# Edge network of a graph kernel: both groups' segment sums in one PSUM bank, constants in the other

## The edit

The window sums of both groups go to one PSUM bank (`sg[0]`, 64 columns each). The other bank holds, through the edge network, the slot counts that the one-hot of the window is compared with (`iota`) and the gate's vector (`gate_w2_now`), both read from SBUF before. One copy puts the vector there; the slot counts are written there at the start of each round. TensorE now starts a group only after the window of the group before it has been added, and VectorE issues each window's addition right after the gate column of the next group's first quad, ahead of the one-hots of the adjacency blocks; before, it stood behind them, behind the gate's product and behind the addition of the next quad. The second layer keeps its own slot counts in SBUF.

```diff
+CONSTANT_COPIES = 1
...
-        iota, gate_w2_now = iota_now[:, :], gate_w2[:, :]
+        fixed = sg[1][:, :]
+        iota, gate_w2_now = fixed[:, 0:WINDOW], fixed[:, WINDOW:WINDOW + D]
+        sums = [sg[0][:, WINDOW * g:WINDOW * (g + 1)] for g in range(GROUPS_PER_ITER)]
...
+        s_spread = sem("constants_in_psum")
...
-                    if s % 2 == 0 and not first:
-                        pe.wait_ge(s_acc, GROUPS_PER_ITER * (n - 1) + s // 2 + 1)
+                    if s % 2 == 0 and not (first and s == 0):
+                        pe.wait_ge(s_acc, GROUPS_PER_ITER * n + s // 2)
                     for t in range(QUAD):
-                        op = nc.tensor.matmul(sg[s // 2][0:ACC_ROWS, 0:WINDOW], msg[s % 2][:, t, :],
+                        op = nc.tensor.matmul(sums[s // 2][0:ACC_ROWS, :], msg[s % 2][:, t, :],
                                               hot[s % 2][:, t, :], start=(s % 2 == 0 and t == 0),
                                               stop=(s % 2 == 1 and t == QUAD - 1))
...
-                dve.wait_ge(s_sum, sums)
-                v.tensor_tensor(window, window, sg[g][0:rows, 0:WINDOW], ALU.add).then_inc(s_done, 1)
+                dve.wait_ge(s_sum, value)
+                v.tensor_tensor(window, window, sums[g][0:rows, :], ALU.add).then_inc(s_done, 1)
...
+            v.tensor_copy(gate_w2_now, gate_w2[:, :]).then_inc(s_spread, 1)
+            dve.wait_ge(s_spread, CONSTANT_COPIES)
...
                 for s in range(QUADS_PER_ITER):
                     gate(it, n, s, not (first and s < 2))
+                    if s == 0 and not first:
+                        window_sum(it - 1, n - 1, 1, False)
+                    if s == 2:
+                        window_sum(it, n, 0, first)
                     if build:
                         spread_sides(s, build[1])
...
                         add(it + 1, n + 1, s + 2 - QUADS_PER_ITER)
-                    if s == 0 and not first:
-                        window_sum(it - 1, n - 1, 1, False)
-                    if s == 2:
-                        window_sum(it, n, 0, first)
```

More of the change, by code:

```diff
@@ L1542, in _, with add_window @@
             new_source(CHUNKS - 1, (CHUNKS - 1) % 2)
-            def add_window(it, n, g, rows, first, s_sum, sums, s_done):
+            def add_window(it, n, g, rows, first, s_sum, value, s_done):
                 start = dve.value_load(base_i[0:1, bass.ds(it * GROUPS_PER_ITER + g, 1)], min_val=0, max_val=NODES)
```

## The computation

```python
def _L0_gnn_ref(x, edge_index, edge_attr, mW1, mb1, mW2, mb2, gW1, gb1, gW2, gb2, uW1, ...):
    src, dst = (edge_index[0], edge_index[1])
    edge_input = jnp.concatenate([x[src], edge_attr], axis=-1)        # 96 + 32 features
    messages = _gelu(edge_input @ mW1 + mb1) @ mW2 + mb2
    gates = jax.nn.sigmoid(_gelu(edge_input @ gW1 + gb1) @ gW2 + gb2)  # gW2: 96 x 1
    aggregated = jax.ops.segment_sum(messages * gates, dst, num_segments=x.shape[0])
    ...
# the second layer: two graph convolutions over the same edges
    out = jax.ops.segment_sum(norm[:, None] * h[row], col, num_segments=n)
```

## The kernel as it stood

| what | value |
|---|---|
| time, median of 3 runs | 11115.72 us (11096.37 to 11138.34) |
| the profiled execution: its own time / its span | 11122.52 us / 11120.7 us |
| granted TensorE clock, mean over the span | 0.856 |
| busy: TensorE / VectorE / ScalarE / GpSimd | 75% / 47% / 26% / 59% |
| stretch 3000 to 4200 us: TensorE / VectorE / ScalarE / GpSimd busy | 813.77 / 793.91 / 606.81 / 660.57 us |
| the same stretch: TensorE clock, DMA share, GB/s | 0.85, 0.57, 166 |

### Its profile

One profiled execution on the slowest core, in us unless ns is written; L12 is line 12 of the kernel. 1 busy time (PEld: TensorE's weight loads), 2 busy tenths in 40 slices (PEclk: granted clock), 3 DMA queues, 4 the chain that ended last, 5 costly groups with the idle time before them and its releaser, 6 DMA issues.

```text
span 11120.7 us, 142907 instructions
## 1 busy us (share of the span) xinstructions
PE 8288.0 (75%) x34304; PEld 4583.2 (41%) x34304; DVE 5272.0 (47%) x16329; ACT 2920.2 (26%) x6512; POOL 6505.9 (59%) x6616
## 2 busy tenths in 40 slices
PE   5566666666666666666666898888884888889886
PEld 4344444444444444444443343444343334334343
DVE  5566666666666666666661323322223232323223
ACT  4355555555555455545530000000000000000000
POOL 4655555555555555555556666666665666666663
PEclk8688888888888888888867999999995999999997
DMA  4255555555555555555544776677664677667666
GB/s 153 78 161 169 166 165 168 166 169 169 169 168 164 163 165 169 163 164 168 165 146 152 255 266 249 251 254 252 247 241 131 232 260 257 248 235 268 238 249 218
DMA packets 1279506, 2188.64 MB, mean 197 GB/s; under 512 B 304704, under 2 KB 1074641, under 8 KB 1207425
## 3 DMA queue, kind: packets, MB, share of 16 engines
q10 hardware_dynamic: 81728, 1014.65, 24.0%
q1 hardware_dynamic: 939632, 698.97, 21.3%
q0 software_dynamic: 258000, 473.55, 15.0%
HBM read 1611.56 MB, written 575.00 MB: 197 GB/s over the span
## 4 chain that ended last, share of the span: by engine, by line
PE 56%; another core or an unknown queue 14%; issue 13%; ACT 8%; DVE 2%; POOL 1%; DVEq 1%; DMA 1%; ACTq 0%; SPq 0%; POOLq 0%
PE bd L1180 32%; PE bd L1076 11%; PE sg L1167 5%; ACT blocks L1306 3%; PE sg L1095 2%; PE pb L1065 2%; ACT msg L1298 2%; PE pa L1065 2%; ACT hid L1285 2%; ACT buf_h L1291 1%; POOL hid L973 1%; DVE one_hot_src L1638 1%; POOL feat_in L973 1%; PE sg L1137 0%
## 5 line engine op out<-in xcount | busy, mean ns | idle before, releaser
L928 POOL DMA_INDIRECT hid<-src_table,src_ids x3127 | 3025.0, 967 | 2412.3 <-ACT msg L1298 1418.1
L1180 PE MATMUL bd<-ring,table_sb 128*96 128x504 f32 x7840 | 3643.9, 616 | 326.6 <-issue 323.7
L1076 PE MATMUL bd<-one_hot_dst,one_hot_src 128*128 128x343 bf16 x8640 | 1839.2, 359 | 1588.3 <-ACT blocks L1306 1434.7
L973 POOL DMA_INDIRECT hid<-conv_table,hid x2028 | 1994.1, 983 | 1069.1 <-issue 616.8
L1180 PEld LDWEIGHTS bd<-ring,table_sb 128*96 128x96 f32 x7840 | 1308.2, 171 | 2388.2 <-issue 2388.2
L1076 PEld LDWEIGHTS bd<-one_hot_dst,one_hot_src 128*128 128x128 bf16 x8640 | 884.7, 110 | 2433.3 <-issue 1925.0
L1306 ACT ACTIVATE blocks<-bd 128x686 f32<-128x686 f32 x1440 | 1148.4, 797 | 2459.7 <-remote 1584.3
L973 POOL DMA_INDIRECT feat_in<-conv_table,hid x1344 | 1303.2, 970 | 724.1 <-issue 504.2
L1638 DVE TENSOR_SCALAR one_hot_src<-iota_lo,side_now 128x128 bf16<-128x128 bf16 x4320 | 1127.5, 326 | 0.0
L1902 DVE TENSOR_TENSOR acc<-acc,sg 96x64 f32 x424 | 92.5, 218 | 2001.1 <-remote 1237.2
L1298 ACT ACTIVATE msg<-hid,msg 128x96 f32<-128x96 f32 x3136 | 905.4, 362 | 128.8 <-DVE msg L1622 73.0
(11 more groups left out here) (225 smaller groups left out, 6713.4 us busy)
## 6 DMA issues: line engine op xcount, KB each, us to landing
ring<-adjacency ACTq DMA_DIRECT2D x560, 1764.0 KB
adjacency<-blocks SPq DMA_DIRECT2D x720, 686.0 KB
attr<-in_attr SPq DMA_DIRECT2D x392, 128.0 KB
hid<-src_table,src_ids POOLq DMA_INDIRECT x3127
hid<-conv_table,hid POOLq DMA_INDIRECT x2028
feat_in<-conv_table,hid POOLq DMA_INDIRECT x1344
conv_table<-table_sb SPq DMA_DIRECT2D x28, 336.0 KB, 2.4
feat_half<-feat_keep SPq DMA_DIRECT2D x56, 168.0 KB
```

Source lines behind the costliest of these rows:

```text
L928: pool.indirect_dma_start(out=hid[s][:, t, :], out_offset=None, in_=src_rows, in_offset=bass.IndirectOffsetOnAxis(ap=src_ids[s // 2][:, j: ...
L973: pool.indirect_dma_start(out=conv_g[j][slot][:, t, :], out_offset=None, in_=conv_rows[l], in_offset=bass.IndirectOffsetOnAxis(ap=conv_ids ...
L1076: op = nc.tensor.matmul(bd[:, 512 * h:512 * h + HALF_Z], y[:, k, :], z[:, Z_PAD * h:Z_PAD * h + HALF_Z], start=(k == 0), stop=(k == 2))
L1180: op = nc.tensor.matmul(side_ps[w].rearrange("r (q z) -> r q z", q=UNIT_QUADS), table_sb[:, D * k:D * (k + 1)], ring[slot][:, :, QUAD_FANS ...
```

## Forecast, written ahead of the run

The prediction took the adjacency blocks' store, with the filling of the halves, to set the edge network's pace. With PSUM operands mostly hidden, the window sum at 0 to 15 us and the wait free, it forecast no change: 11,112 us, range 11,055 to 11,165.

## On the chip

New time over old: 1.0064, so slower.

The change made the kernel slower: 11169.27 us (median of 11 runs) against 11102.51 us, a ratio of 1.0064 with a 95% interval of 1.0046 to 1.0081. The prediction was 11,112 us, and no change.

A forecast was written before the change was run, and what follows sets the result against it.

The forecast's parts named there:

- the window sum costs 0 to 15 us: Edge network, VectorE: moving the 213 ns window sum ahead of the one-hots adds 0 to 15 us, not the full 83 us.
- nothing for the shared bank with its wait and constants: Edge network: the shared bank's wait is free; PSUM operands add at most 24 us of VectorE time, mostly inside its waits.
- VectorE waits in between: Edge network: VectorE waits between the window sum's new place and the next comparison, leaving 0 to 15 us of 83 us.
- The segment sum was released long before: Edge network: the group the moved window sum adds was released a block copy and a tanh earlier.
- The stricter wait costs nothing: Shared bank: the sum follows the gate column at once, while ScalarE weighs four tiles at 362 ns before TensorE starts.
- At most 15 ns for a PSUM operand: VectorE's gate product and slot comparison, one operand from PSUM: at most 15 ns difference each, 24 us of VectorE time.
- The blocks' store sets the pace: Edge network: the adjacency blocks' store, with filling the halves, sets the pace; ScalarE waits 257.7 us for it in 800 us.
- The rival that was priced at 66 us: GpSimd's gathers: contention with VectorE's double SBUF reads costs 66 us; removing it gives about 11,050 us; faster had chance 0.17.

## Review

### Why the prediction was wrong

**The outcome and its cause.** The kernel became slower by 0.64% (1.0046 to 1.0081), on a later chip by 0.43% (1.0027 to 1.0060). Two parts of the change cost time, each by itself. The new place of the window sums on VectorE, behind the gate columns of quads 0 and 2 and ahead of the adjacency one-hots, took 1.0018 (1.0002 to 1.0034) alone. The shared bank with TensorE's stricter wait and the constants in PSUM, the window sums in their old place, took 1.0032 (1.0016 to 1.0048). Together they are the change. With the constants put back into SBUF and all else changed, the kernel took 1.0035 (1.0018 to 1.0051), so place, bank and wait cost time without the constants too. How much of the second part is the bank, the wait or the constants is not shown, as their differences lie within the intervals.

**The steps that failed: "the window sum costs 0 to 15 us", and nothing for the shared bank with its wait and constants.** The first priced the move by the operation's 213 ns and took the same time back ahead of the next comparison. The move alone took 18 us (2 to 38), and what it moved was not mainly the operation. In front of it stand the load of the window's start into a register, address arithmetic and two register waits, 0.8 us of VectorE's sequencer per window sum. Before, they had mostly run under an addition of 0.95 us. Behind a gate column of 0.17 us they show, and VectorE's idle time ahead of the window sum went from 89 to 440 us in 4,800 us: register work from 62 to 258 us, waiting for the segment sum from 19 to 165 us. By the medians this term is the smaller part of the miss. The rest, by subtraction 0.25% with the later measurement (1.0043 against 1.0018, just clear of the two intervals) and 0.46% with the first, falls on the bank, its wait and the constants. The sum had the wait at nothing and the constants at 24 us of VectorE's time, mostly hidden.

**"VectorE waits in between" was right for most of it, and not for enough.** Its waits for the tanh fell by 274 us, against 351 us of new idle time. The next waits behind the new place are those at the gate columns of quads 1 and 3. In the kernel before VectorE waited at 245 of about 343 of them, 575 us in all; where it doesn't wait, a delay is passed on. TensorE's weight loads waited 320 us for the one-hots (38 us before). But this wait doesn't follow the time: the weight loads waited 261 us for the one-hots with the move alone (1.0018), 113 us with the move and an older window to add (1.0016), and 228 us in a kernel that was faster than before (0.9961). So it isn't shown to be the path of the loss.

**"The segment sum was released long before" was wrong too.** It stood on the order of the operations and the end of TensorE's records. The signal comes later: in 58 of 341 cases over 1 us behind the gate column, up to 6 us. With the same place and an older window to add, this wait was gone (156 us with the move alone), and the kernel still took 1.0016 (1.0001 to 1.0030). With the window's start read early, the register work was nearly gone (32 in place of 258 us) and the wait left (197 us): 1.0010 (0.9995 to 1.0025). Each edit removed its own part of the idle time, 173 and 186 us of 430, and neither changed the time by more than the intervals. So neither is shown to be the cost of the move.

**What stays open.** With the window sums behind the gate columns of quads 1 and 3, the idle time ahead of them was larger still (464 us) and the kernel was faster than before, 0.9961 (0.9942 to 0.9979). On the same chip the move behind quads 0 and 2 had taken 1.0018 (1.0002 to 1.0034). So it matters which quads bear the delay. In their old place, one quad later, they gave 0.9991 (0.9973 to 1.0008), so the age of the sum alone isn't the reason. One lead that was not tested: the next gate columns behind quads 1 and 3 are those of quads 0 and 2, where VectorE waited more in the kernel before (737 us at 293 of them, against 575 us at 245). That fits the sign of the difference, but doesn't say why the kernel became faster than before. Why even quads are the costly ones stays open. So does the kernel with its constants in PSUM and nothing else changed, which was never run.

**"The stricter wait costs nothing".** In the old place the stricter wait alone makes TensorE wait 204 us for the window sums (1.4 us before) and gives 1.0010 (0.9996 to 1.0025); in the new place TensorE hardly waits for them from 600 us on, as the prediction said (ahead of that, while VectorE prepares the side edges, its weight loads wait 125 us for them over the whole span, 12 us before the change). By 532 us of the span the changed kernel was 12.5 us behind the kernel before in one profile and 1.1 us in another, so no steady cost of these early waits shows. That TensorE doesn't wait is what the new place buys; without the shared bank there was nothing to buy. That the bank as a whole costs nothing was not borne out: with the old place, the wait and the PSUM constants it took 1.0032 (1.0016 to 1.0048).

**"At most 15 ns for a PSUM operand" held for the operations.** The gate product went from 548 to 545 ns, the addition, which read PSUM before too, stayed at 948 ns.

**"The blocks' store sets the pace" was not borne out.** ScalarE's long waits stand ahead of the block copy that follows a gelu and precedes a weighing, which is the odd one of a quad's two blocks. By the code only the first block of a half, which is an even one, waits for a store; the odd ones wait for TensorE's product. Of 1513 us whose releaser the profile doesn't name, 1072 us stand ahead of odd blocks and 330 us ahead of the first blocks of a half. The prediction read the store's landing into all of them.

**The rival that was priced at 66 us was real, and worth nothing.** The prediction gave a chance to a faster kernel, should GpSimd's gathers be held up by VectorE operations that read SBUF twice. GpSimd's gather averaged 957, 956 and 951 ns in the three kernels with the constants in PSUM, and 966 to 970 ns in the eight with the constants in SBUF. That is 9 to 19 ns on 3,127 gathers, 28 to 59 us of GpSimd's time, and none of it is seen at the end; GpSimd waited longer for ScalarE's weighing (1418.1 us before, 1463.4 us after). The Trainium skill, "SBUF — State Buffer", says under "Who interferes with whom" that a VectorE instruction with two SBUF inputs contends with a GpSimd instruction that reads SBUF; these runs agree, with 9 to 19 ns a gather. The argument against it, that GpSimd's speed is slack, held.

### What to carry to other kernels

Look at what the sequencer does ahead of an instruction before moving it. A dynamic address took 0.9 us from the start of its load here, and 1.6 us where the load itself took 0.94 us; it is hidden under a long operation and bare behind a short one, however short the operation itself. But idle time that shows up is not yet lost time: 440 us of it came with a slower kernel and 464 us, one quad later, with a faster one. A later wait of the same engine takes some of the delay back, so count how many of the waits stand behind the new place, and measure the place by itself. And split an idle time by what each instruction in it waits for: when removing either part leaves the time within its interval, say so instead of naming one.

### What the runs showed of the hardware

TensorE's signals can come long after its recorded matmuls, whose ends the profile models. In the changed kernel a segment sum's matmuls stand at 1526.6 to 1527.5 us, and the window sum that waits for them starts seven microseconds later. The block product behind them ends at 1529.6 us, and its copy starts five microseconds later:

```profile
1526.59 0.88 PE L1099 MATMUL sg<-hot,msg 128*98 128x64 f32 x8
...
1528.56 1.03 PE L1080 MATMUL bd<-one_hot_dst,one_hot_src 128*128 128x343 bf16 x6 [1.10 <-issue]
...
1534.77 0.74 ACT L1310 ACTIVATE blocks<-bd 128x686 f32<-128x686 f32 x1 [5.47 <-remote]
1534.80 0.22 DVE L1555 TENSOR_TENSOR acc<-acc,sg 98x64 f32 x1 [6.03 <-remote]
1535.11 0.40 DVE L1642 TENSOR_SCALAR one_hot_dst<-iota_z,side_now 128x688 bf16<-128x688 f16 x1
1535.41 0.89 ACT L1302 ACTIVATE msg<-hid,msg 128x96 f32<-128x96 f32 x3
```

The semaphore records of the trace have the two signals at 1534.67 and 1534.75 us. Of the 681 segment sums from 600 to 5400 us 647 have a signal of their own in the trace, and 258 of these came over 2 us behind the end of the matmuls' record; in the kernel before it was 271 of 647 (of 687). So it is no effect of the change. It may be where much of ScalarE's "remote" wait comes from. What holds the signals back was not found.
